# Swin attention kernel on 8 cores: query and a third of the keys from one 128-row product, the other keys from two 64-column tiles, keys placed by DMA

### What does this kernel compute?

```python
xn = layernorm(x) * g + b
xw = window_partition(roll(xn, -shift))            # (windows, N, 96), N = 64 or 49
q, k, v = split(xw @ qkv_w + qkv_b)                # 6 heads of 16 channels each
attn = einsum('bhnd,bhmd->bhnm', q * 16 ** -0.5, k) + rel_bias + mask
out = softmax(attn) @ v                            # back to (windows, N, 96)
x1 = x + roll(window_merge(out @ proj_w + proj_b), shift)
y = x1 + gelu(layernorm(x1) @ w1 + b1) @ w2 + b2
```

### What was edited?

From quad 1 on, a product with 128 weight columns yields the 96 query channels and the first 32 key channels (heads 0 and 1). The other 64 key channels come from two products of half of the quad's tokens each, which write rows 0 to 63 and 64 to 127 of one bank. ScalarE copies the first product out once, with a scale per row, and the two halves into a raw tile; six DMAs of SyncE then put each head's 16 rows into its place in `k_t`, whose other entries stay zero. The score product waits for all six. In the first block the banks of queries and keys are exchanged, and the query product moves behind the output product of the hidden layer; in the last block it moves to the head of the step. Values, keys and that output product, all with weights 64 columns wide in the first block, stand together.

VectorE computes the statistics of the first normalisation one step earlier, forms the mean with one instruction less, and multiplies the attention output by the inverse sums in one instruction in place of four. Loads of the later weights and stores of the result are spread over the steps of SyncE's program. The raw tile lies in a weight staging buffer.

```diff
+        def place_first_pair(j):
+            n = shape.tiles(j)
+            sp.wait_ge(q_copied, j + 1)
+            for e in range(2):
+                rows = slice(HEAD_DIM * e, HEAD_DIM * (e + 1))
+                sp.dma_start(k_t[rows, e, 0:n], q_t[C:P][rows, 0:n, :, 0:N]).then_inc(k_placed, DMA)
+        def place_other_pairs(j):
+            n = shape.tiles(j)
+            sp.wait_ge(k_copied, j + 1)
+            for head in range(HEADS - 2):
+                rows = slice(HEAD_DIM * head, HEAD_DIM * (head + 1))
+                sp.dma_start(k_t[2 * HEAD_DIM:C][rows, head % 2, 0:n], k_raw[rows, 0:n]).then_inc(k_placed, DMA)
...
         def key(j):
...
+            for rows, tiles in token_halves(n):
+                last = pe.matmul(k_bank[rows, 0:(tiles.stop - tiles.start) * TOKENS], wqkv[:, P:2 * C],
+                                 xn1_t[:, tiles, :, 0:N], start=True, stop=True)
+            last.then_inc(k_done, 1)
+        def query(j):
...
+            rows = C if j == 0 else P
+            pe.matmul(by_token(q_bank, n)[0:rows], wqkv[:, 0:rows], xn1_t[:, 0:n, :, 0:N],
+                      start=True, stop=True).then_inc(q_done, 1)
...
         def score(j):
             pe.wait_ge(q_copied, j + 1)
             pe.wait_ge(k_copied, j + 1)
+            if j > 0:
+                pe.wait_ge(k_placed, HEADS * DMA * j)
...
             elif s == 1 and j < FINAL:
-                pe.wait_ge(k_copied, j + 2)
+                pe.wait_ge(k_copied if k_bank is pt_bank[1] else q_copied, j + 2)
...
         # TensorE's step
+            if after and from_image and k >= 0:
+                query(k + 1)
             if after:
                 key(k + 1)
                 value(k + 1)
...
             if earlier:
                 mlp_out(k - 2)
+            if placed and to_image and k <= QUADS:
+                take_y(k - 3)
+            if after and not from_image and k >= 0:
+                query(k + 1)
...
             if here:
                 attend(k, 0)
-            if after:
+            if after and k < 0:
                 query(k + 1)
...
         # ScalarE's copies and step
+            for rows, tiles in token_halves(n):
+                wide = tiles.stop - tiles.start
+                last = copy(k_raw[:, tiles], by_token(k_bank, wide)[rows])
             last.then_inc(k_copied, 1)
...
+            act.activation(q_t[:, 0:n, :, 0:N], by_token(q_bank, n), ACT.Copy, scale=consts.q_scale[:, 0:1]
+                           ).then_inc(q_copied, 1)
...
+            if further and not from_image:
+                key_copy(k + 2)
             if after:
                 exp(k + 1, 0)
-            if further:
+            if further and from_image:
+                if k > -2:
+                    query_copy(k + 2)
                 key_copy(k + 2)
             if after:
                 exp(k + 1, 1)
                 exp(k + 1, 2)
+            if further and not from_image and k > -2:
+                query_copy(k + 2)
```

More of the change, by code:

```diff
@@ L88, in __init__ @@
         self.minus_half = ctx.enter_context(nc.sbuf_tensor("minus_half", [P, 2, TILES], F32))
+        self.q_scale = ctx.enter_context(nc.sbuf_tensor("q_scale", [P, 1], F32))
         self.cleared = nc.alloc_semaphore("ident_cleared")
@@ L97, in make, with scale_query @@
         pool.memset(self.ones[:, :], 1.0).then_inc(self.cleared, 1)
+    def scale_query(self, dve):
+        dve.memset(self.q_scale[0:C, :], HEAD_DIM ** -0.5)
+        dve.memset(self.q_scale[C:P, :], 1.0)
 class SwinWeights:
@@ L249, with __init__ @@
 class SwinBuffers:
-    def __init__(self, nc, ctx, name, shape, from_image):
+    def __init__(self, nc, ctx, name, shape, from_image, k_raw):
         def sb(label, dims):
@@ L266, in __init__ @@
         self.xn2_t, self.att_t = (sb(f"{s}_t", [P, TILES, 2, N]) for s in ("xn2", "att"))
-        self.q_t = sb("q_t", [C, TILES, 2, SLOT])
+        self.q_t = sb("q_t", [P, TILES, 2, SLOT])
+        self.k_raw = k_raw[:, 0:TILES * 2 * N].rearrange("p (t b n) -> p t b n", t=TILES, b=2)
         self.k_t = sb("k_t", [C, 2, TILES, 2, N])
@@ L326, in swin_block @@
     xn2, xn1_t, xn2_t, att_t, q_t = buffers.xn2, buffers.xn1_t, buffers.xn2_t, buffers.att_t, buffers.q_t
-    k_t, v_pair, prob, row_max, prob_t = buffers.k_t, buffers.v_pair, buffers.prob, buffers.row_max, buffers.prob_t
+    k_raw, k_t, v_pair, prob, row_max, prob_t = buffers.k_raw, buffers.k_t, buffers.v_pair, buffers.prob, buffers.row_max, buffers.prob_t
     inv_sum, att, hid_t = buffers.inv_sum, buffers.att, buffers.hid_t
     pads_done = buffers.pads_done
-    v_bank, k_bank, q_bank, xn1_bank = banks[0], banks[2], banks[3], banks[7]
+    v_bank, xn1_bank = banks[0], banks[7]
+    k_bank, q_bank = (banks[3], banks[2]) if x_in is None else (banks[2], banks[3])
     s_bank = [banks[5], banks[2], banks[3]]
@@ L352, in norms_in_one, with token_halves @@
         return [(slice(norm, norm + 1), shape.tiles(j)) for norm, j in norms]
+    def token_halves(n):
+        return [(slice(SLOT * h, SLOT * (h + 1)), slice(2 * h, min(2 * h + 2, n))) for h in range(2) if 2 * h < n]
     def by_slot(ps, n):
@@ L376, in swin_block @@
         x_cut, x_taken, x_copied = sem("x_cut"), sem("x_taken"), sem("x_copied")
-    stats_done, sums_done, mean_done, var_done, rstd_done = (
-        sem(s) for s in ("stats_done", "sums_done", "mean_done", "var_done", "rstd_done"))
+    first_stats_done, second_stats_done, sums_done, mean_done, var_done, rstd_done = (
+        sem(s) for s in ("first_stats_done", "second_stats_done", "sums_done", "mean_done", "var_done", "rstd_done"))
     xn1_done = sem("xn1_done")
@@ L382, in swin_block @@
     k_done, k_copied = sem("k_done"), sem("k_copied")
+    k_placed = sem("k_placed")
     v_done, v_copied = sem("v_done"), sem("v_copied")
@@ L402, in load_x, with store_y, step @@
             sp.dma_start(x_all[:, windows, :], x_in[:, windows, :]).then_inc(x_loaded[n], DMA)
+        def place_first_pair(j):
[10 more added lines that the diff above has]
+                sp.dma_start(k_t[2 * HEAD_DIM:C][rows, head % 2, 0:n], k_raw[rows, 0:n]).then_inc(k_placed, DMA)
+        def store_y(j):
+            n = shape.tiles(j)
+            sp.wait_ge(y_done, j + 1)
+            sp.dma_start(y_out[:, TILES * j:TILES * j + n, :], y[j % 2][:, 0:n, :]).then_inc(y_stored[j % 2], DMA)
+        def step(k):
+            if 0 < k + 1 < QUADS:
+                if from_image:
+                    place_first_pair(k + 1)
+                    place_other_pairs(k + 1)
+                else:
+                    place_other_pairs(k + 1)
+                    place_first_pair(k + 1)
+            if not from_image:
+                later.load(sp, k)
+            if 0 <= k - 2 < QUADS and not to_image:
+                store_y(k - 2)
         if not from_image:
@@ L411, in _ @@
                 load_x(n)
-        later.load(sp)
+        swin_steps(shape, step)
         if not to_image:
[L414 to L418, removed]
             for i in range(2):
@@ L462, in xn1_transposed, with bank_free @@
             transpose_quad(xn1_bank, xn1, TOKENS, shape.tiles(j)).then_inc(xn1_t_done, 1)
+        def bank_free(bank, j):
+            if j > 0:
+                pe.wait_ge(s_added, SLOTS * (j - 1) + 2 if bank is banks[2] else SLOTS * j)
         def key(j):
@@ L466, in key @@
             pe.wait_ge(xn1_t_copied, j + 1)
[L467 to L472, removed]
+            bank_free(k_bank, j)
+            if j == 0:
+                if not from_image:
+                    pe.wait_ge(weights.folded, 1)
+                pe.matmul(by_token(k_bank, n)[0:C], wqkv[:, C:2 * C], xn1_t[:, 0:n, :, 0:N],
+                          start=True, stop=True).then_inc(k_done, 1)
+                return
+            for rows, tiles in token_halves(n):
+                last = pe.matmul(k_bank[rows, 0:(tiles.stop - tiles.start) * TOKENS], wqkv[:, P:2 * C],
+                                 xn1_t[:, tiles, :, 0:N], start=True, stop=True)
+            last.then_inc(k_done, 1)
         def query(j):
             n = shape.tiles(j)
-            if j > 0:
-                pe.wait_ge(s_added, SLOTS * j)
-            pe.matmul(by_token(q_bank, n)[0:C], wqkv[:, 0:C], xn1_t[:, 0:n, :, 0:N],
+            pe.wait_ge(xn1_t_copied, j + 1)
+            bank_free(q_bank, j)
+            rows = C if j == 0 else P
+            pe.matmul(by_token(q_bank, n)[0:rows], wqkv[:, 0:rows], xn1_t[:, 0:n, :, 0:N],
                       start=True, stop=True).then_inc(q_done, 1)
         def value(j):
+            pe.wait_ge(xn1_t_copied, j + 1)
+            if j == 0 and not from_image:
+                pe.wait_ge(weights.folded, 1)
             if j > 2:
@@ L591, in step @@
                 before.wait_for_sums(pe, 4)
-            if placed and to_image and k <= QUADS:
-                take_y(k - 3)
+            if after and from_image and k >= 0:
+                query(k + 1)
             if after:
@@ L693, in key_copy @@
                 act.wait_ge(pads_done, 2)
```

(98 more changed lines are left out.)

### Where does the old version spend its time?

The page is one execution under the profiler, slowest core; times in us unless marked ns, Lnnn a source line. Parts: engine busy times, 40 slices in busy tenths (PEclk is TensorE's granted clock), DMA queues, the critical chain, the costliest instruction groups (busy, mean ns, idle before and its releaser), DMA issues.

```text
span 470.6 us, 15721 instructions; the slowest of 8 cores (468.6 to 470.6 us)
## 1 busy us (share of the span) xinstructions
PE 445.8 (95%) x6459; PEld 315.7 (67%) x6459; DVE 355.3 (75%) x1254; ACT 311.1 (66%) x540; POOL 286.6 (61%) x413
## 2 busy tenths in 40 slices
PE   6789999999999999899999988999999999999996
PEld 4366777676777676554253456888777888877874
DVE  7878777977788976423736999888888888888762
ACT  1367778787768777563352457777777777777771
POOL 5568688855657442145095469777777777766331
PEclk9999999999999999999999999999999999999999
DMA  6414700000000000044061000000000000000000
GB/s 132 144 14 108 163 8 1 3 2 3 1 3 3 1 3 1 2 102 114 10 170 39 1 3 1 16 15 16 14 15 16 14 16 15 16 14 17 14 14 26
DMA packets 15322, 14.93 MB, mean 32 GB/s; under 512 B 10160, under 2 KB 14036, under 8 KB 14932
## 3 DMA queue, kind: packets, MB, share of 16 engines
q1 hardware_dynamic: 11884, 11.08, 9.4%
q0 software_dynamic: 1536, 2.50, 2.1%
q10 hardware_dynamic: 1832, 0.37, 0.5%
HBM read 6.38 MB, written 2.41 MB: 19 GB/s over the span
## 4 chain that ended last, share of the span: by engine, by line
PE 73%; DVE 11%; POOL 5%; SPq 4%; issue 3%; DMA 2%; ACT 2%; POOLq 0%; ACTq 0%; DVEq 0%
PE bank L570 14%; PE bank L580 11%; PE bank L523 7%; PE bank L513 6%; PE bank L426 6%; PE bank L500 5%; PE bank L544 4%; PE bank L488 4%; PE bank L478 4%; SPq L1496 4%; PE bank L471 4%; PE bank L1597 3%; PE bank L535 2%; DMA first_x_all<-x 2%; POOL last_rstd L779 1%
## 5 line engine op out<-in xcount | busy, mean ns | idle before, releaser
L787 POOL TENSOR_TENSOR first_prob<-first_prob,first_row_max 128x512 f32<-128x512 f32 (+1 forms) x39 | 38.6, 992 | 36.6 <-DVE first_row_max L941 36.3
L787 POOL TENSOR_TENSOR last_prob<-last_prob,last_row_max 128x392 f32<-128x392 f32 x48 | 40.6, 850 | 22.3 <-DVE last_row_max L941 22.3
L779 POOL TENSOR_TENSOR last_rstd<-last_moments,minus_half 98x8 f32<-98x8 f32 (+1 forms) x19 | 27.7, 1456 | 36.9 <-DVE last_moments L887 36.9
L779 POOL TENSOR_TENSOR first_rstd<-first_moments,minus_half 128x8 f32<-128x8 f32 (+2 forms) x17 | 22.2, 1308 | 33.8 <-DVE first_moments L887 33.8
L570 PE MATMUL bank<-last_xn_t,last_w 128*128 128x392 f32 x96 | 41.0, 516 | 1.2 <-ACT last_xn_t L680 1.2
L810 POOL TENSOR_SCALAR last_xn<-last_x_all,last_moments,last_rstd 98x96 f32<-98x96 f32 x56 | 39.8, 718 | 1.5
L1706 POOL DMA_DIRECT2D conv_down<-conv_front x48 | 23.8, 504 | 26.6 <-ACT conv_front L1217 26.3
L570 PE MATMUL bank<-first_xn_t,first_w 128*128 128x512 f32 (+1 forms) x78 | 38.7, 586 | 1.1 <-ACT first_xn_t L680 0.7
L580 PE MATMUL bank<-last_w,last_hid_t 128*98 128x96 f32 x384 | 36.9, 253 | 0.0
L580 PEld LDWEIGHTS bank<-last_w,last_hid_t 128*98 128x98 f32 x384 | 34.6, 167 | 1.8 <-issue 0.2
L680 ACT ACTIVATE last_prob_t<-bank 128x392 f32<-128x392 f32 x48 | 22.2, 503 | 19.5 <-PE bank L513 19.5
(11 more groups left out here) (227 smaller groups left out, 1161.3 us busy)
## 6 DMA issues: line engine op xcount, KB each, us to landing
conv_down<-conv_front SPq DMA_DIRECT2D x48, 50.8 KB, 2.4
conv_down<-conv_front POOLq DMA_DIRECT2D x48, 50.8 KB, 2.2
conv_w_hyper<-L_Wh SPq DMA_DIRECT2D x2, 1188.0 KB, 11.3
y<-last_y SPq DMA_DIRECT2D x16, 147.0 KB
first_x_all<-x SPq DMA_DIRECT2D x1, 1392.0 KB, 7.8
first_x_all<-x SPq DMA_DIRECT2D x1, 768.0 KB, 7.8
first_w<-L_w ACTq DMA_DIRECT2D x2, 144.0 KB
last_w<-L_w SPq DMA_DIRECT2D x2, 144.0 KB
```

The lines of the kernel that those rows point to most:

```text
L779: last = pool.tensor_tensor(rstd[:, norms, 0:n], moments[:, 5, norms, 0:n], minus_half[0:TOKENS, norms, 0:n], ALU.pow)
L787: pool.tensor_tensor(logits, logits, row_max[:, s, 0:2 * n].unsqueeze(2).to_broadcast([P, 2 * n, N]), ALU.subtract).then_inc(sub_done, 1)
```

### How fast was the old version?

| what | value |
|---|---|
| median of 3 timed runs | 473.24 us (472.82 to 473.93) |
| profiled execution, span of the slowest core | 470.6 us (all cores 468.6 to 470.6) |
| granted TensorE clock, mean of each core | 0.993 to 1.000 of full speed |
| busy share of the span: TensorE, its weight loads, VectorE, ScalarE, GpSimd | 95%, 67%, 75%, 66%, 61% |
| chain that ended last, share: TensorE, VectorE, GpSimd, DMA queue of SyncE | 73%, 11%, 5%, 4% |
| TensorE busy from 44 to 168 us (first block) | 123.51 of 124.00 us |
| TensorE busy from 286 to 456 us (last block) | 168.23 of 170.00 us |

### What was predicted before the run?

The prediction took TensorE to bound both transformer blocks. Its terms, 473.2 - 5.7 (last block) - 5.5 (first block) + 3 (transposition wait) + 3 (scores' wait for DMAs), gave 467.0 us, with a range of 459 to 476 us.

### Did it help?

Run time went up by 6.9%.

The changed kernel takes 506.89 us (median of 4 runs) beside 473.59 us for the kernel before in the same session: 1.0689 times, with a 95% interval of 1.0648 to 1.0730. The profiled execution took 507.91 us, with spans of 494.5 to 506.0 us; its slowest core is core 7.

What follows compares the result with a forecast made beforehand.

Steps and rivals of the forecast that it cites:

- TensorE bounds the kernel and the key product shrinks to half: Both blocks: TensorE busy 123.51 of 124 and 168.23 of 170 us; key halves run side by side, costing half a product.
- the 5.7 us of the last block: Last block: the key product in two halves saves 0.38 us in each of 15 quads, 5.7 us.
- the second transposition would wait 0.25 us a step for the copy of the query: First block: the second transposition waits for the query product's copy, 0.25 us a step, adding 3 us.
- the scores would wait only in the last block, 0.2 us a step: Last block: scores wait for six DMAs; 0.2 us a step allowed, adding 3 us.
- The way to the other side that was named: Last block: issues of 0.7 us or more, keys over 1 us late every quad, about 480 us; slower overall: chance 0.20.
- 11.3 as the forecast took from the mean distance of the stores: Last block: scores follow about 11.3 us after those at 384.76, near 396.1 us, or 395.7 with the shorter step.
- 3.4 to 4.1: Last block: four issues and a landing after the key copies take 3.4 to 4.1 us, against 3.5 to 3.7 slack.
- the 11.2 us forecast: Gain from shorter key products: 5.7 us in the last block and 5.5 us in the first, over 11 quads.

### Why was the prediction wrong?

The main cause of the outcome is the wait of the score products for the DMAs that place the keys. On the slowest core it adds up to 19.0 us in the first block and 6.3 us in the last. With all work of the change kept, but queries and keys in two tiles each and the scores computed from the keys of the quad before, which were placed a step earlier, the kernel took 472.7 us in place of 505.9. The forecast was 467 us; its own terms add up to 468.0.

- **That TensorE bounds the kernel and the key product shrinks to half** was right. The two halves ran side by side (the values followed 0.44 us after their start in place of 0.95 in the first block, 0.38 in place of 0.76 in the last), and an undisturbed step of the first block fell by 0.51 us, as forecast.
- **That the 5.7 us of the last block would show in the time** was wrong. Steps there took 11.99 us beside 11.96, and 11.97 without the wait for keys. The query product at the head of the step pushes the hidden layer's output product back; an addition on VectorE waits for that, the second normalisation stands behind the addition, and TensorE waits 0.3 us for the normalised tokens. With the addition and the normalisation swapped, on top of the wait removed, steps took 11.65 us and the kernel 468.0. No run moved the query product back, so its part is read from the timelines: the output product starts 6.35 us after the scores with the change, 5.99 before it. The forecast counted TensorE's time and did not follow what the moved product releases.
- **That the second transposition would wait 0.25 us a step for the copy of the query** was set too high. From the query product to the transposition of the normalised tokens the first block took 2.38 us, the same work 2.23 us before, and the step still fell by its full half microsecond.
- **That the scores would wait only in the last block, 0.2 us a step** is the step that failed most. An undisturbed issue and landing were sized well: 0.57 to 0.63 us and about 2 us in the median, beside the 0.32 to 0.58 and 2.4 us assumed. The Trainium skill, in "DMA: Bandwidth & Descriptors", section "Anatomy of one DMA — SWDGE (gpsimd) path", puts the fixed cost of a DMA on that path at some 2.0 us. The medians of 1.9 to 2.1 us here, on SyncE's queue, are close to it. What was missing is that the placements share SyncE's program with the weight loads that the same change spreads between them. One load stood waiting until GpSimd had cleared a tile, and the placements behind it came 9 us late; two loads of 1188 KB held the DMA engines, and a placement landed after 6 us in place of 2. With three groups of loads issued later on the same queue, and nothing else changed, the kernel took 484.0 us, 21.9 us less. The first block, where the forecast had no wait for placed keys at all, held most of it.
- **The way to the other side that was named**, late placements in every quad of the last block and about 480 us, had the right kind of wait in the wrong place. In the last block the placements were late mainly at quads 1, 2 and 4 (1.8 to 2.3 us); in quads 1 and 2 no output product yet stands between keys and scores, and at quad 4 one placement landed after 3.9 us in place of 1.9, for a reason that is open. In the later steps the 0.2 us a step allowed for did not show: the keys came 0.1 us before the scores, in a step that the normalisation held at 11.99 us. That these waits stayed small was partly luck, as errors worked against each other. Scores stood 11.96 us apart before, not 11.3 as the forecast took from the mean distance of the stores, which left more time; and from the end of the key copies to the last landing it took 4.6 us, not 3.4 to 4.1 (four issues and a landing at the forecast's own figures make 3.7 to 4.7), as the two issues for the first pair of heads stood ahead of the four.
- **That a wait costs only its own length** was assumed without saying so. Behind a wait of 4.2 us the granted clock stood at 0.50, the score product took 2.00 us in place of 1.12, and the next step 16.37 us in place of 13.50. With products of constants in the waits the clock came back (0.982 to 0.993 in place of 0.953 to 0.965), but the time was 505.4 us, hardly less, so that the clock's share of the loss stays open. Beside the kernel without the wait the first block took 27.0 us more on the slowest core, 19.0 of them in waits; the other 8.0 us are what followed the waits, the slower clock among them.
- **The rest of the change** is not neutral either. With the old key path put back, and order, loads and the VectorE changes kept, the kernel took 484.4 us, 11 us more than before, with steps of 12.33 us in the last block; the forecast had put 3 us on it. That kernel took 11.7 us more than the one with the new key path and no wait. So the shorter products seem to have won about the 11.2 us forecast, and the rest of the change to have taken it back; the two kernels differ in the copies of the keys and the second tiles too, so this is an inference.

### What carries over to other kernels?

A DMA on the critical path inherits everything that stands before it in the program of the engine that issues it, waits included: read that program from the top, and price what can stand there, not the DMA alone on an idle queue. When a product is moved within a step, follow what it releases on the other engines down to the next instruction of the bounding engine that needs it. Time saved on a full engine shows only as far as the second longest loop allows: here the loop through the addition and the normalisation kept the step at 11.97 us, where 11.65 us was possible.

### What did the runs show of the hardware that had not been expected?

- An issue on SyncE has no fixed price. Those that place 16 partitions of keys took 0.57 to 0.63 us each in the median; the store of 98 partitions of the result, which had taken 0.32 us (320 to 353 ns) before, took 0.59 us in the median of the changed kernel, where it follows four placements. With the placements undone and the rest kept it took 0.32 us again. The reason is open.
- With the wait for placed keys the cores differed: spans ran from 494.5 to 506.0 us in one execution, against 468.6 to 470.6 us before, and the wait behind the two large loads from 2.8 to 4.8 us between the cores.
- A fall of the granted clock to half and the time lost are not the same thing: with the waits filled the clock recovered by some 0.03 on average, and the time moved by 0.5 us, less than its interval.
